# A mixture-of-experts layer on eight cores: the order of ScalarE's weight casts, and how far gate/up runs ahead

**Trace summary.** How to read it: one execution, slowest core, us unless ns; L and a number is a source line. 1 busy time by engine, 2 the same in 40 slices (tenths; PEclk the granted TensorE clock), 3 DMA queues, 4 the chain that set the end, 5 groups by cost and what they waited for, 6 DMA issues and landing times. The chain is left out here.

```text
span 348.5 us, 7041 instructions; the slowest of 8 cores (347.0 to 348.5 us)
## 1 busy us (share of the span) xinstructions
PE 311.2 (89%) x2428; PEld 245.5 (70%) x2446; DVE 249.5 (72%) x557; ACT 173.6 (50%) x385; POOL 169.0 (48%) x178
## 2 busy tenths in 40 slices
PE   7997999899889978989998888889989899899994
PEld 2575899896788646658976777546655566479994
DVE  3677888884698699957465555556688767469986
ACT  1576676742645557636535444225352356445631
POOL 1399614451354568031312664689824750166850
PEclk9999999999999999999999999999999999999999
DMA  7858603383000290049033100290000000270000
GB/s 183 271 167 254 144 2 116 156 168 113 1 2 1 75 311 40 0 139 300 15 137 123 47 0 2 80 319 11 3 1 2 2 0 2 91 259 16 1 2 30
DMA packets 12380, 31.25 MB, mean 90 GB/s; under 512 B 4149, under 2 KB 7993, under 8 KB 10426
## 3 DMA queue, kind: packets, MB, share of 16 engines
q1 hardware_dynamic: 12058, 29.37, 27.7%
q0 software_dynamic: 288, 1.44, 1.4%
HBM read 30.54 MB, written 0.26 MB: 88 GB/s over the span
## 5 line engine op out<-in xcount | busy, mean ns | idle before, releaser
L129 DVE TENSOR_TENSOR moe_wl<-moe_raw,moe_wh 128x768 fp32r<-128x768 f32 x37 | 38.2, 1040 | 26.1 <-ACT moe_wh L121 26.1
L121 ACT CAST moe_wh<-moe_raw 128x768 fp32r<-128x768 f32 x45 | 37.4, 835 | 0.0
L3070 POOL TENSOR_TENSOR L1moe_hl<-L1moe_hf,L1moe_hh 128x256 fp32r<-128x256 f32 x22 | 16.3, 744 | 40.9 <-ACT L1moe_hh L3110 40.9
L1526 ACT ACTIVATE L_pT<-L_psE 128x1024 f32<-128x1024 f32 x20 | 20.5, 1024 | 27.6 <-PE L_psE L1490 27.6
L1505 DVE TENSOR_REDUCE L_mxp<-L_psS 128x8 f32<-128x1024 f32 (+2 forms) x24 | 24.7, 1040 | 6.0 <-PE L_psS L1481 5.9
L545 POOL TENSOR_TENSOR moe_wl<-moe_raw,moe_wh 128x1024 fp32r<-128x1024 f32 x9 | 21.5, 2384 | 9.2 <-ACT moe_wh L535 8.5
L3110 ACT CAST L1moe_hh<-L1moe_hf 128x256 fp32r<-128x256 f32 x22 | 8.9, 407 | 30.0 <-DVE L1moe_hf L3003 30.0
L535 POOL CAST moe_wh<-moe_raw 128x1024 fp32r<-128x1024 f32 x9 | 11.7, 1309 | 19.7 <-PE l_psY L702 19.7
L129 POOL TENSOR_TENSOR moe_wl<-moe_raw,moe_wh 128x768 fp32r<-128x768 f32 x10 | 18.5, 1847 | 2.8 <-DVE L3moe_hl L2396 2.5
L2911 PE MATMUL L1moe_psGU<-L1in_xh,moe_wh 128*128 128x256 f32 x88 | 18.8, 295 | 1.2 <-issue 1.0
L2940 PE MATMUL L1moe_psY<-moe_wh,L1moe_hh 128*128 128x256 f32 x44 | 13.6, 308 | 5.7 <-POOL L1moe_hl L3070 5.7
(11 more groups left out here) (495 smaller groups left out, 1049.8 us busy)
## 6 DMA issues: line engine op xcount, KB each, us to landing
moe_raw<-in_L_pack SPq DMA_DIRECT2D x14, 1152.0 KB, 8.4
moe_raw<-in_L_attn SPq DMA_DIRECT2D x12, 512.0 KB, 7.1
moe_raw<-in_L_pack SPq DMA_DIRECT2D x2, 768.0 KB, 5.6
L1moe_spread<-in_c_gate_spread POOLq DMA_DIRECT2D x1, 1152.0 KB, 10.5
moe_raw<-in_L_pack SPq DMA_DIRECT2D x1, 384.0 KB, 4.5
x<-in_x SPq DMA_DIRECT2D x1, 256.0 KB, 3.2
w_L1q<-in_L_xattn_Wq SPq DMA_DIRECT2D x1, 256.0 KB
w_L1d<-in_L_xattn_Wkv_dca SPq DMA_DIRECT2D x1, 256.0 KB
```

Of the source, the lines that this page charges most:

```text
L121: copy(self.c.wh[:, s], self.c.raw[:, s]).then_inc(self.s_hi, 1)
L129: ops.tensor_tensor(self.c.wl[:, s], self.c.raw[:, s], self.c.wh[:, s].bitcast(F32), ALU.subtract).then_inc(self.s_lo, 1)
L1526: nc.scalar.activation(pT[m % 2][:], psE[:], ACT.Exp, scale=SCALE).then_inc(s_ex, 1)
L3070: nc.gpsimd.tensor_tensor(hl[u % SETS][:], hf[u % HF][:], hh[u % SETS][:].bitcast(F32), ALU.subtract).then_inc(s_hl, 1)
```

**Old kernel.**

- time, median of 3 runs: 350.66 us (349.63 to 351.52)
- profiled execution's own time: 350.39 us
- its span, slowest core (all cores): 348.5 us (347.0 to 348.5)
- busy, share of span: TensorE, VectorE, ScalarE, GpSimd: 89%, 72%, 50%, 48%
- granted TensorE clock, mean of that core: 0.999
- layer 1's gate/up, first and last start: 154.5 to 214.6 us
- TensorE busy, 167 to 172 us: 5.00 of 5 us
- TensorE busy, 182 to 187, 192 to 197 us: 3.52, 3.86 of 5 us

**Task.**

```python
h = _layernorm(x).reshape(T, 256)
scores = softmax(h @ gate_w.T)
topk_w, topk_idx = top_k(scores, 6)
cw = zeros((T, 16)).at[arange(T)[:, None], topk_idx].add(topk_w)
for e in range(16):
    g = h @ w_gate[e].T
    u = h @ w_up[e].T
    y = y + cw[:, e:e + 1] * (silu(g) * u @ w_down[e].T)
x = x + y
```

**Change tried.**

`LOOK` goes from 4 to 5 and `NEXT` from 2 to 3, and there are four buffers of high and low hidden parts in place of three. In the loop ScalarE casts piece u + 8, after a wait for down product u - 1, ahead of rounding hidden chunk u + 3; before, it rounded chunk u + 2 and then cast piece u + 7 after a wait for down product u - 2. Ahead of the loop, gate/up 3 moves in front of the turning of the gates, gate/up 4 comes behind it, three spreads are made, and the casts of pieces 6 and 7 and the low part of piece 6 change places as shown.

```diff
--- before.py
+++ after.py
@@ -2821,8 +2821,8 @@
     nc = c.nc
     ring = c.rings[name]
     U = ring.pieces
-    LOOK, NEXT = 4, 2
-    SG, HF, SETS, GU = 4, 6, 3, 4
+    LOOK, NEXT = 5, 3
+    SG, HF, SETS, GU = 4, 6, 4, 4
     EARLY = 4
     following = NextAttention(c, after)
     late = range(inp.ready, B)
@@ -2951,8 +2951,9 @@
                 following.pe_K(pe, psKV[1], 1)
                 for b in range(B):
                     following.pe_V(pe, psKV[b], b)
+                gate_up(3)
                 turn_gates()
-                gate_up(3)
+                gate_up(4)
                 for u in range(NEXT):
                     spread_gates(u)
                 for u in range(U):
@@ -3034,10 +3035,11 @@
                 v.tensor_tensor(parts[:, :, E:], cw[:], parts[:, :, 0:E].bitcast(F32), ALU.subtract).then_inc(s_cw, 1)
                 for u in range(LOOK - 1):
                     hidden(u)
+                low(6)
                 gated(0)
-                low(6)
                 hidden(LOOK - 1)
-                gated(1)
+                for u in range(1, NEXT):
+                    gated(u)
                 for u in range(U):
                     if u + LOOK < U:
                         hidden(u + LOOK)
@@ -3116,21 +3118,24 @@
                 silu(2)
                 for b in range(B):
                     following.act_V(act, psKV[b], b)
+                ring.act_high(act, 6)
+                silu(3)
                 act.wait_ge(s_ct, 1)
                 act.wait_ge(s_zr, 1)
                 nc.scalar.copy(rows[0:2 * E, :], psY[0][0:2 * E, 0, :]).then_inc(s_rows, 1)
-                ring.act_high(act, 6)
                 high(0)
-                silu(3)
-                high(1)
+                silu(4)
+                for u in range(1, NEXT):
+                    high(u)
+                ring.act_high(act, 7)
                 for u in range(U):
                     if u + LOOK < U:
                         silu(u + LOOK)
+                    if u + 8 < U:
+                        wait(act, s_y, u)
+                        ring.act_high(act, u + 8)
                     if u + NEXT < U:
                         high(u + NEXT)
-                    if u + 7 < U:
-                        wait(act, s_y, u - 1)
-                        ring.act_high(act, u + 7)
                     if u == 5:
                         rt.act_functions(act)
                 nc.scalar.preload_act_table_set("natural_log_exp_and_others")
```

**Predicted.** The prediction took a VectorE-ScalarE ping-pong of 3.1 us a unit as the bound. Saving 13 x 0.7 = 9 us, less about 1 at the start and 0.5 for the rotation tables, gave 7.5 us saved: 343 us, range 339.5 to 347.

**Effect.** The edit saved 3.4% of the run time.

The kernel takes 339.35 us (median) against 351.09 us for the kernel before in the same session. One of the four runs in that median was slow, 366.22 us with a granted clock of 0.83 to 0.91 on cores 0 to 3; the fast ones took 338.45 to 339.79 us, and ratios here go by fast runs. The ratio is 0.9661, with a 95% interval of 0.9624 to 0.9698: 3.4% faster, 11.7 us less by the medians. The range on record began at 339.5 us, so the kernel came out just under it, and the saving was 1.6 times the 7.5 us that were forecast.

The account below looks back on a forecast made before the run.

Parts of the forecast that it names:

- The cause: Layer 1's expert loop: VectorE and ScalarE wait by turns; casting weights before rounding removes VectorE's 1.28 us idle per unit.
- the weights' low part: Made by VectorE's subtraction after ScalarE's weight cast; TensorE was said to need it for the next product.
- TensorE as the new floor, 2.25 us: Expert loop: with the ping-pong gone, TensorE's gate/up, gate spread and down set the least time, 2.25 us a unit.
- the 2.4 us a unit: Expert loop after the change: expected step for each of 13 units, saving 0.7 us each, 9 us together.
- a loop of 4.7 us for two units: Gate/up, SiLU, product, gating, subtraction and handovers in sequence, said to give back some of the gain.
- 1.48 us for the subtraction: VectorE's subtraction for a weight piece, a 1.48 us term of the two-unit loop.
- 0.6 us for handovers: Passing work between engines in the two-unit loop, put at some 0.6 us as an estimate.
- the rotation tables: VectorE's work on these tables, which less slack now hides: about 0.5 us off the saving.
- 3.1 us a unit: Expert loop before the change: 13 steps from unit 8, 3.1 us each, set by VectorE and ScalarE.
- The start: First down product comes behind a fifth gate/up and a third spread: about 1 us off the saving.

**Why the prediction came out too small.**

**The cause was right.** The forecast was that VectorE and ScalarE wait for each other by turns, and that casting the weights ahead of rounding the hidden chunk ends this. That is the main cause, and it is shown by experiment: with the cast and the rounding changing places on ScalarE's list and nothing else, the kernel took 340.4 us against 350.3 us, 9.9 of the 11.7 us. With everything but that order the kernel took 351.4 us, no gain at all. In the trace VectorE's idle time of 1.28 us before each subtraction, 16 times in the stage, is gone but for one, and the distance of two gate/up products fell from a mean of 3.1 us to 2.26 us, which is TensorE's own work for a unit.

That TensorE needs the weights' low part in each turn is borne out too. In the trace before, gate/up of a unit starts some 0.1 us after the end of the subtraction that makes its low part, here 196.63 + 1.23 = 197.86 for unit 16, and so at every unit from 10 to 21 (timeline, 194 to 204 us):

```profile
196.63 1.23 DVE L129 TENSOR_TENSOR moe_wl<-moe_raw,moe_wh 128x768 fp32r<-128x768 f32 x1 [1.28 <-ACT moe_wh L121]
...
197.97 0.46 PE L2911 MATMUL L1moe_psGU<-L1in_xh,moe_wh 128*128 128x256 f32 x2
```

**TensorE as the new floor, 2.25 us, was right; the step that failed is the 2.4 us a unit taken on top of it.** The forecast added up a loop of 4.7 us for two units, from the start of gate/up to the end of a subtraction, with 1.48 us for the subtraction and 0.6 us for handovers, and took 2.4 us a unit from it. Measured from unit 8 to unit 21: 202.60 - 172.50 = 30.1 us, 13 steps of 2.32, and 2.26 in nearly all of them. That is 10.3 us less than the 40.4 of before, where 9, less 0.5 for the rotation tables, were forecast. In the trace the path from the start of gate/up (191.30) to the end of the subtraction (194.06 + 0.95 = 195.01) is 3.7 us, not 4.7, and the gate/up that follows two units on starts at 195.82, so 0.8 us are to spare: the loop is shorter than TensorE's work for two units, 4.5 us, and adds nothing. Two terms were too large:

- The subtraction takes 0.95 us (median 0.952 after), not 1.48, and it did so before as well: in the stage its median was 0.958 us, and only four of its 17 subtractions, between 193 and 205 us, took 1.23 to 1.49 us. In that stretch GpSimd rotates keys, and the 1.48 was read there. With 0.95 in its place the forecast's own sum is 4.2 us, already less than TensorE's 4.5. The forecast's 3.1 us a unit was a mean in the same way: from unit 10 on the steps before were 2.9 us, but 3.2 to 3.4 at units 14 to 18, for the most part in the stretch of the key rotations, and 4.44 at unit 12. The Trainium skill (SBUF — State Buffer, "SBUF: two separate sides") says that VectorE with two SBUF inputs and GpSimd reading SBUF take a shared port pair by an exclusive lock, and that the one that starts first keeps it for its whole instruction. The trace agrees in direction: 1.48 us for the subtraction where GpSimd had started 0.06 us ahead of it, 0.95 where it was alone or first.
- The handovers hardly cost anything. From start to start it is 1.62 us from gate/up to SiLU, 0.47 to the product, 0.34 to the gating and 0.33 to the subtraction. The operations of VectorE thus follow each other in less than their recorded 0.42 and 0.41 us, and in all some 0.2 us take the place of the 0.6.

**The start was forecast to lose about 1 us and lost nothing.** The first down product does come later, 12.5 us after the first gate/up instead of 10.8, as it stands behind a fifth gate/up and a third spread. But TensorE works in most of that time, and gate/up of unit 8 starts 18.1 us after the first instead of 18.3. Work that is only done earlier is no cost to the engine that does it here.

**The rotation tables were right in size, but not in their reason.** Their VectorE work costs 0.67 us at one place: gate/up of unit 12 starts 2.93 us after that of unit 11, right at the end of the low part's subtraction (182.07). Forecast was 0.5, because less slack would hide it. But before, nothing hid it: the step to unit 12 took 4.44 us where its neighbours took 2.90, as VectorE was itself in the loop that set the pace. The 0.67 us belong to the deeper lead of gate/up: with the order changed and gate/up still four units ahead, that step is 2.26 us. Each unit that gate/up runs further ahead takes a unit of slack from the weights' low part.

**The end of the stage was not in the sum.** From the last gate/up to the residual addition it takes 6.27 us instead of 7.11, 0.84 us less, as TensorE no longer waits for GpSimd's low parts between the last down products. The parts add up: 10.3 + 0.2 + 0.8 = 11.3 of the stage's 11.4 us. Against the 7.5 us of the forecast, the steps from unit 8 on gave 1.8 us more, the start 1.2 and the end 0.8.

**What the deeper lead is worth had not been told apart.** It is 1.1 to 1.5 us by the medians and 2.0 to 2.4 us by the ratios, and only with the new order. Of its two halves one does the work: with the order changed, gating three units ahead with four buffers, and gate/up still four ahead, the kernel took 338.85 us (ratio 0.9666, the whole change 0.9661, the order alone 0.9717 and 0.9729). With gate/up five ahead and gating still two it took 342.2 us, more than the 340.4 to 340.8 of the order alone, with intervals that just overlap. The earlier gating gives GpSimd a unit more to rotate keys in before down needs its low part: TensorE's waits for it fell from 3.1 to 0.8 us. With the deeper lead of gate/up alone they are 2.8 us, and the step to unit 12 is 2.91 us in place of 2.26. Whether this step is what makes that kernel about 1 us slower was not tried.

That the cast may go one piece further on was counted as part of the cure. It is not: the same piece, cast earlier in the list, gave 340.4 us, one piece further on 340.8 us, with intervals that overlap.

**What to carry to other kernels.**

Where each of two in-order engines waits for the other within one turn of a loop, look for the independent operation that stands behind the wait, and put it ahead: here exchanging the weight cast and the rounding on ScalarE's list was worth 9.9 us, while more lead and buffers without that were worth nothing. After that, take a duration for the forecast from the median of all its rows and not from one row, here 0.96 and not 1.48 us; see what the other engines do in the row that you read; and ask whether a loop is longer than the work that the limiting engine has anyway; if it is shorter, it adds nothing. And change the lead of each stage by itself: more lead for one (gating, here) covers another engine's extra work, more for another (gate/up) only uses up slack.

**What the runs showed of the hardware that was not expected.**

Which of VectorE and GpSimd slows down depends on who starts first. The same subtraction of 128x768 takes 0.95 us when it is alone or when GpSimd's operation begins during it, and 1.06 to 1.49 us when GpSimd is already at work. GpSimd's subtraction of 128x256 has a median of 0.74 us before, where it mostly ran while VectorE was idle, and 0.94 us after, where it mostly begins inside VectorE's subtraction; the longest took 1.47 us. Two pairs in the timeline after show both orders (x2 are two operations in one row):

```profile
183.21 0.95 DVE L129 TENSOR_TENSOR moe_wl<-moe_raw,moe_wh 128x768 fp32r<-128x768 f32 x1
...
183.81 0.95 POOL L3072 TENSOR_TENSOR L1moe_hl<-L1moe_hf,L1moe_hh 128x256 fp32r<-128x256 f32 x1 [1.15 <-ACT L1moe_hh L3112]
...
189.49 1.73 POOL L2300 TENSOR_TENSOR kr_u<-keys,sin 128x128 f32<-128x128 f32 x2
...
189.54 1.29 DVE L129 TENSOR_TENSOR moe_wl<-moe_raw,moe_wh 128x768 fp32r<-128x768 f32 x1
```

At 183.81 GpSimd starts inside the subtraction and is the one stretched, 0.95 us in place of 0.74; at 189.54 VectorE starts 0.05 us behind GpSimd and takes 1.29 us.
